# A graph layer's edge stage: the table fill issued from ScalarE, gathers 16 steps ahead, the rest two by two

**Profile.** How to read it: one execution, slowest core, us unless ns; L and a number is a source line. 1 busy time by engine, 2 the same in 40 slices (tenths; PEclk the granted TensorE clock), 3 DMA queues, 4 the chain that set the end, 5 groups by cost and what they waited for, 6 DMA issues and landing times.

```text
span 1350.2 us, 26020 instructions
## 1 busy us (share of the span) xinstructions
PE 1100.5 (82%) x5566; PEld 857.9 (64%) x5566; DVE 1133.1 (84%) x5128; ACT 915.0 (68%) x1967; POOL 1127.0 (83%) x1192
## 2 busy tenths in 40 slices
PE   0777567550007999999999999999999999999998
PEld 0777567550005777777777777777777777777775
DVE  4999666760008999999999999999999999999993
ACT  2444222310006888889888888988888898888885
POOL 5717888866656999999999999999999999999996
PEclk9888766775558999999999999999999999999999
DMA  8995444422321222222222222222222222222221
GB/s 287 401 381 132 73 87 75 73 28 25 27 19 50 94 71 93 74 89 86 77 93 70 93 73 90 85 78 93 70 93 74 89 83 80 93 70 93 75 81 39
DMA packets 85985, 130.30 MB, mean 97 GB/s; under 512 B 20318, under 2 KB 34023, under 8 KB 85944
## 3 DMA queue, kind: packets, MB, share of 16 engines
q1 hardware_dynamic: 65080, 117.00, 25.6%
q0 software_dynamic: 20864, 12.85, 7.0%
HBM read 71.47 MB, written 58.30 MB: 96 GB/s over the span
## 4 chain that ended last, share of the span: by engine, by line
DVE 51%; issue 25%; POOL 14%; DMA 5%; PE 2%; ACT 1%; DVEq 1%; SPq 0%; POOLq 0%; ACTq 0%
POOL aggregate_table L391 10%; DVE raw L774 6%; DVE w L805 5%; DVE z L831 5%; DVE raw L798 5%; DVE raw L749 5%; DVE y L733 4%; DMA aggregate_table<-sums,where_i 4%; POOL xs L377 3%; DVE x L744 3%; DVE mv L762 3%; DVE mv L787 3%; DVE mv L812 2%; DVE var L792 1%; DVE same L628 1%
## 5 line engine op out<-in xcount | busy, mean ns | idle before, releaser
L503 ACT ACTIVATE hT<-ps_h,bf_all 128x512 f32<-128x512 f32 x392 | 270.8, 692 | 7.0 <-PE ps_h L895 1.0
L407 POOL TENSOR_TENSOR hT_lo<-hT,hT_hi 128x512 fp32r<-128x512 f32 x196 | 246.6, 1280 | 3.3 <-ACT hT_hi L508 3.3
L391 POOL DMA_INDIRECT aggregate_table<-sums,where_i x100 | 163.8, 1638 | 91.7 <-issue 33.5
L439 POOL TENSOR_SCALAR xn<-x,r,nb 128x128 f32<-128x128 f32 x392 | 206.3, 538 | 19.8 <-POOL nb L433 19.8
L831 DVE SCALAR_TENSOR_TENSOR z<-w,r,tab 128x128 f32<-128x128 f32 x392 | 119.6, 364 | 102.4 <-DMA tab<-aggregate_table 102.1
L910 PE MATMUL ps_y<-hT,wf 128*128 128x512 f32 x392 | 200.4, 593 | 1.3 <-ACT hT L503 1.3
L424 POOL TENSOR_TENSOR r<-var,neg_half 128x8 f32<-128x8 f32 x98 | 162.8, 1661 | 17.9 <-DVE var L768 8.6
L895 PE MATMUL ps_h<-xT_hi,wf_hi 128*128 128x512 f32 x392 | 170.8, 436 | 1.0 <-DVE xT_lo L757 1.0
L895 PE MATMUL ps_h<-xT_lo,wf_hi 128*128 128x512 f32 x392 | 155.3, 396 | 0.0
L895 PE MATMUL ps_h<-xT_hi,wf_lo 128*128 128x512 f32 x392 | 154.5, 394 | 0.0
L877 PE MATMUL ps_zy<-ident,z 128*128 128x128 f32 x392 | 59.7, 275 | 110.5 <-DVE z L831 110.5
(11 more groups left out here) (116 smaller groups left out, 2882.3 us busy)
## 6 DMA issues: line engine op xcount, KB each, us to landing
aggregate_table<-fill_rows SPq DMA_DIRECT2D x25, 1024.0 KB, 12.9
xn<-x_dram SPq DMA_DIRECT2D x98, 256.0 KB, 2.9
tab<-aggregate_table SPq DMA_DIRECT2D x98, 256.0 KB, 2.7
out_dram<-y SPq DMA_DIRECT2D x98, 256.0 KB, 2.0
dst_row_i<-dst_dram SPq DMA_DIRECT2D x24, 256.0 KB, 4.2
attr<-edge_attr_dram SPq DMA_DIRECT2D x24, 256.0 KB, 5.0
xs<-x_dram,src_i POOLq DMA_INDIRECT x100, 4.7
aggregate_table<-sums,where_i POOLq DMA_INDIRECT x100, 3.3
```

The costliest lines, as they stand in the source:

```text
L391: nc.gpsimd.indirect_dma_start(table, bass.IndirectOffsetOnAxis(where_i[k][0:parts, j:j + 1], 0), sums[k][0:parts, j, :], None, compute_op ...
L407: nc.gpsimd.tensor_tensor(hT_lo[:, c, :], hT[:, c, :], hT_hi[:, c, :].bitcast(f32), ALU.subtract).then_inc(n_gelu_lo, 1)
L439: last_xn2 = nc.gpsimd.tensor_scalar(xn2[g.slot(2)][:, j, :], x2[g.slot(2)][:, j, :], r3[:, j:j + 1], nb3[:, j:j + 1], ALU.mult, ALU.add)
L503: nc.scalar.activation(hT[:, c, :], ps_h[c % 3][:, :], ACT.Gelu, bias=bf1_all[:, c:c + 1]).then_inc(n_gelu, 1)
```

**Timings so far.**

| | before |
|---|---|
| median of 3 runs | 1353.12 us (1352.47 to 1353.77) |
| the profiled execution, its own time | 1352.18 us |
| span of that profile | 1350.2 us |
| busy share: PE, DVE, ACT, POOL | 82%, 84%, 68%, 83% |
| fill: transfers, median issue to landing | 25 of 1 MB, 12.9 us |
| gathers, busy mean of one on POOL | 100, 1036 ns |
| scatters, busy mean of one on POOL | 100, 1638 ns |
| scatters, median issue to landing | 3.3 us |

**Computes.**

```python
h    = relu(layernorm(x))
xn   = layernorm(h) * g1 + b1
msg  = relu(xn[src] + edge_attr)                  # one row per edge
aggr = segment_sum(msg, dst, num_segments=50000)
t    = relu(((1 + eps_gin) * xn + aggr) @ Wg1 + bg1) @ Wg2 + bg2
x2   = h + t
f    = gelu((layernorm(x2) * g2 + b2) @ Wf1 + bf1) @ Wf2 + bf2
out  = x + (x2 + f)
```

**Change tried.** The 25 fills are issued by ScalarE ahead of its edge work, with no limit on how many are in flight and one semaphore for all. The gathers lead by 16 steps: the first 64 go out ahead of all scatters, the other 36 two at a time behind each step's scatters. The ring of gather buffers grows from 8 to 16; the additional buffers are tiles (`hT`, `res`) that only the node stage uses.

```diff
--- before.py
+++ after.py
@@ -118,15 +118,14 @@
         wf2_lo = sb("wf2_lo", [P, SPLIT, P], f32r)
 
 
-        LEAD = 12
-        ER, GR, SR = 4, 8, 12
-        FR = 4
+        LEAD = 16
+        ER, GR, SR = 4, 16, 12
+        SPREAD = 2
         src_i = sb("src_i", [P, STEPS, TILES], i32)
         dst_i = sb("dst_i", [P, STEPS, TILES], i32)
         dst_f = sb("dst_f", [P, STEPS, TILES])
         dst_row_i = [sb(f"dst_row_i{k}", [P, ROWS], i32) for k in range(ER)]
         attr = [sb(f"attr{k}", [P, TILES, P]) for k in range(ER)]
-        xs = [sb(f"xs{k}", [P, TILES, P]) for k in range(GR)]
         us = sb("us", [P, TILES, P])
         ws = sb("ws", [P, TILES, P])
         attr_b = sb("attr_b", [P, TILES, P])
@@ -188,6 +187,11 @@
         y = [sb(f"y{k}", [P, TILES, P]) for k in range(2)]
 
 
+        xs = [sb(f"xs{k}", [P, TILES, P]) for k in range(GR - HC - XR)]
+        xs += [hT[:, c, :].rearrange("p (j f) -> p j f", j=TILES) for c in range(HC)]
+        xs += res
+
+
         ps_zy = pb("ps_zy", [P, ROWS])
         ps_x = pb("ps_x", [P, ROWS])
         ps_g = pb("ps_g", [P, ROWS])
@@ -199,7 +203,7 @@
 
 
         params_in, weights_in, consts_set, ident_ready, prep = sem("params_in"), sem("weights_in"), sem("consts_set"), sem("ident_ready"), sem("prep")
-        bf1_folded, parts_ready, fill_ready, table_filled = sem("bf1_folded"), sem("parts_ready"), sem("fill_ready"), [sem(f"table_filled_{k}") for k in range(FR)]
+        bf1_folded, parts_ready, fill_ready, table_filled = sem("bf1_folded"), sem("parts_ready"), sem("fill_ready"), sem("table_filled")
 
         index_in, edge_in, gathered = sem("index_in"), [sem(f"edge_in_{k}") for k in range(ER)], [sem(f"gathered_{k}") for k in range(GR)]
         es_raw, es_mv, es_neg, es_u, es_raw2, es_mv2 = (sem(n) for n in ("es_raw", "es_mv", "es_neg", "es_u", "es_raw2", "es_mv2"))
@@ -291,27 +295,11 @@
                              dst[first:first + parts * TILES].rearrange("(o n) -> o n", o=1).to_broadcast([parts, parts * TILES])).then_inc(edge_in[k], 16)
                 sp.dma_start(attr[k][0:parts, :, :], edge_attr[first:first + parts * TILES, :].rearrange("(p j) f -> p j f", j=TILES)).then_inc(edge_in[k], 16)
 
-            def fill_table(part):
-
-                if part == 0:
-                    sp.wait_ge(fill_ready, 1)
-                if part >= FR:
-                    sp.wait_ge(table_filled[part % FR], 16 * (part // FR))
-                part_rows = TABLE // FILL_PARTS
-                there = table[part * part_rows:(part + 1) * part_rows, :].rearrange("(p r) f -> p (r f)", p=P)
-                runs = part_rows // P // FILL
-                sp.dma_start(there.rearrange("p (r n) -> p r n", r=runs),
-                             fill_rows[:, :].rearrange("p (o n) -> p o n", o=1).to_broadcast([P, runs, FILL * P])).then_inc(table_filled[part % FR], 16)
-
             load_indices()
             load_edges(0)
             load_edges(1)
-            part = 0
             for s in range(2, STEPS):
                 load_edges(s)
-                while part < min(FILL_PARTS, 3 * (s - 1)):
-                    fill_table(part)
-                    part += 1
                 if s == 9:
                     load_weights()
 
@@ -365,25 +353,23 @@
                                     base=0, pattern=[[1, P]], channel_multiplier=-1).then_inc(ident_ready, 1)
 
 
-            def gather_x(s):
+            def gather_x(s, j):
                 k, parts = s % GR, parts_of(s)
-                if s == 0:
+                if s == 0 and j == 0:
                     pool.wait_ge(index_in, 16 * 4)
-                if s >= GR:
+                if s >= GR and j == 0:
                     pool.wait_ge(es_raw, s - GR + 1)
                     pool.wait_ge(es_u, s - GR + 1)
                 nc.gpsimd.nop(nofuse=True)
-                for j in range(TILES):
-                    nc.gpsimd.indirect_dma_start(xs[k][0:parts, j, :], None, x,
-                                                 bass.IndirectOffsetOnAxis(src_i[0:parts, s, j:j + 1], 0)).then_inc(gathered[k], 16)
+                nc.gpsimd.indirect_dma_start(xs[k][0:parts, j, :], None, x,
+                                             bass.IndirectOffsetOnAxis(src_i[0:parts, s, j:j + 1], 0)).then_inc(gathered[k], 16)
 
             def scatter_sums(s):
                 k, parts = s % SR, parts_of(s)
                 pool.wait_ge(es_where, s + 1)
                 pool.wait_ge(es_out, s + 1)
                 if s == 0:
-                    for r in range(FR):
-                        pool.wait_ge(table_filled[r], 16 * len(range(r, FILL_PARTS, FR)))
+                    pool.wait_ge(table_filled, 16 * FILL_PARTS)
                 else:
                     pool.wait_ge(scattered, 16 * TILES * s)
                 nc.gpsimd.nop(nofuse=True)
@@ -391,12 +377,12 @@
                     nc.gpsimd.indirect_dma_start(table, bass.IndirectOffsetOnAxis(where_i[k][0:parts, j:j + 1], 0),
                                                  sums[k][0:parts, j, :], None, compute_op=ALU.add).then_inc(scattered, 16)
 
-            for s in range(LEAD):
-                gather_x(s)
+            for q in range(LEAD * TILES):
+                gather_x(q // TILES, q % TILES)
             for s in range(STEPS):
                 scatter_sums(s)
-                if s + LEAD < STEPS:
-                    gather_x(s + LEAD)
+                for q in range(LEAD * TILES + SPREAD * s, min(LEAD * TILES + SPREAD * (s + 1), STEPS * TILES)):
+                    gather_x(q // TILES, q % TILES)
 
 
             def low_part(g, c):
@@ -447,6 +433,14 @@
 
         @block.scalar
         def _(act):
+            act.wait_ge(fill_ready, 1)
+            part_rows = TABLE // FILL_PARTS
+            runs = part_rows // P // FILL
+            for part in range(FILL_PARTS):
+                there = table[part * part_rows:(part + 1) * part_rows, :].rearrange("(p r) f -> p (r f)", p=P)
+                nc.scalar.dma_start(there.rearrange("p (r n) -> p r n", r=runs),
+                                    fill_rows[:, :].rearrange("p (o n) -> p o n", o=1).to_broadcast([P, runs, FILL * P])).then_inc(table_filled, 16)
+
             def edge_period(stat, message, rows):
                 if message is not None:
```

**Effect.** The edit saved 2.5% of the run time.

| | before | after |
|---|---|---|
| median time | 1353.44 us (1352.47 to 1354.48, 4 runs) | 1319.24 us (1317.18 to 1319.96, 4 runs) |
| span of the profile | 1350.2 us | 1315.3 us |
| first scatter starts | 103.84 us | 93.88 us |
| step 18 starts scattering | 324.49 us | 294.32 us |
| first read of the table | 403.36 us | 368.97 us |

The ratio is 0.9745, with a 95% interval of [0.9728, 0.9762]: the kernel is 34 us faster. The node stage has kept its length, so the whole gain lies ahead of the first read of the table, 34.4 us earlier. It has three parts: the scatters start 10.0 us earlier, the first 18 steps take 200.4 in place of 220.7 us, and the last seven 74.7 in place of 78.9 us.

A forecast was written before the change was run, and what follows sets the result against it. GpSimd's queue, until the last scatter lands, was taken as the bound, with a later stage of unchanged length: start 96 + eighteen steps 187 + seven bare steps 79 = 362 us, 41 us earlier, so 1312 us, range 1302 to 1325.

The forecast's parts named there:

- The direction and the main cause: GpSimd's queue up to the first table read: 16 more gathers fill its idle time, end 41 us earlier; faster 0.93.
- The start: Before the first scatter: 64 gathers end at 94 us, the fill at about 92 to 100, scatters start at about 96.
- the cost of a step with two gathers: Eighteen scatter steps on GpSimd: gathers lie mostly in the landing wait, so 10.4 us each, 187 us in all.
- the rival, VectorE: Steps with two gathers: VectorE, 99% busy, holds up GpSimd's DMA descriptors, making landings late; from the experiments, no chance given.
- The last seven steps: Seven bare scatter steps on GpSimd, the short last step among them: 79 us, from 128.2 - 5 x 9.8.
- ScalarE: Fill issue on ScalarE: 25 issues may hold it 65 us, first sums at about 100 us, costing 5 to 10 us.
- The feared slow outcome: ScalarE held to about 90 us, edge arithmetic at 13.2 us a step, last scatter near 450: 1400 us; slower 0.04.
- The sum: First table read, after the last scatter lands: 96 + 187 + 79 = 362 us, 41 us earlier.

**Why the prediction was right, and where its sum was off.**

**The direction and the main cause.** The forecast was 1312 us, 41 us faster, because gathers would leave the chain of scatters that sets when the node stage can start. Measured were 1319.2 us, 34 us faster, and the cause holds: with the new order of the gathers alone the kernel took 1327.1 us, 27 us less than before; with the fill moved alone 1349.1 us, 5 us less. GpSimd's scatters run one step after the other, and each gather between them that does not fit into the wait for the landing lengthens that chain: 13 steps with four gathers took 13.2 us each, bare steps 9.8 us. The change leaves 36 gathers between scatters in place of 52, and lays them two by two into a wait that was there anyway: 2.6 us in a bare step, and two gathers take GpSimd 2 x 1.3 us.

**The start.** The forecast let the scatters start at about 96 us, behind 64 gathers and the fill. They started at 93.9 us: the gathers ended at 91.3 us, 1.28 us each, and the fill landed at 92.95 us, in place of 102.9 us before. In the kernel before, the 25th fill went out only at 95.8 us, 11.5 us behind the 24th, as ten loads of weights and a pair of edge loads stood between them on SyncE's queue; from ScalarE the last went out at 67.4 us. The 16 additional gathers were not free, though: with the fill moved alone it landed at 87.35 us.

**The step that failed: the cost of a step with two gathers.** It was put at 10.4 us, on the assumption that the last scatter of a step lands as fast as in the bare steps, behind two gathers. It was 11.1 us, 13 us more over 18 steps. In six of the 18 the last scatter landed 5.0 to 5.6 us after its start, where the others took 3.2 to 3.7 us, and GpSimd, done with its two gathers, waited. What held it up were transfers of SyncE issued just then, in most cases the next edge loads, two of 256 KB. With SyncE's loads held back until a step had landed, all 18 landings took 3.2 to 3.8 us, the 18 steps 192.6 in place of 200.4 us, and the kernel 1312.7 us, with VectorE as busy as in the changed kernel. With one of the two loads left out, the late landings shrank to 4.1 to 4.5 us (one run), but for one of 5.9 us behind four loads for the node stage. Four gathers behind a scatter hide such delays, two do not: with the fill moved alone and four gathers a step, steps whose last scatter landed after 5.5 to 6.4 us took 13.1 to 13.6 us, the rest but the last 13.0 to 13.7. In the kernel before, there was little to hide: from its third step with scatters on, SyncE issued nothing in the 3.3 us behind a last scatter.

The Trainium skill says in "DMA: Bandwidth & Descriptors", section "Issuing engines are not separate DMA queues", that transfers started by different engines run on the same 16 DMA engines and interleave. The trace agrees: between the start and the landing of one late scatter, SyncE's queue moved 0.52 MB beside 0.23 MB of GpSimd's. For the rival, VectorE, there is a rule too: the Trainium skill, "SBUF — State Buffer", section "SBUF: two separate sides", warns that certain VectorE operations lock GpSimd out while it writes DMA descriptors. The run with the loads held back doesn't show it: all landings were on time with VectorE busy for 49.23 of 50 us, and at the same work at the same times as in the changed kernel.

The other 5 to 6 us of the 13 are smaller things, which stay with the loads held back (10.6 us a step, and 11.4 to 11.7 us for the last two): the scatters of these steps took a median of 1.62 us, in bare steps 1.55 (VectorE is busy beside the first, but that it is the reason wasn't tested), and the last two steps with gathers, which fetch 53 rows in place of 128, took 1.6 us a gather and 11.4 us a step.

**The last seven steps.** They were put at 79 us, read from the kernel before, and took 74.7 us. In the kernel before, GpSimd pauses for 4.73 us between two scatters of the last step. The kernel that has only the fill moved pauses there too (4.71 us); those with the new order of the gathers do not. Why it pauses isn't settled.

**ScalarE.** The forecast doubted that ScalarE could issue 25 fills without being held, and put a price of 5 to 10 us on it. The doubt was well placed and well sized: 25 issues held it for 61.9 us (65 were estimated), and the first sums came at 90.6 us. That costs nothing directly, as the first scatter waits for the fill. The feared slow outcome, edge arithmetic at 13.2 us a step and 1400 us in all, did not come: it ran at 8.5 us a step. But the hold seems to cost something later. With the fill on SyncE and the gathers as changed, the edge arithmetic starts early and is ahead when the scatters begin: 11 of the 25 pairs of loads are still to come then, against 18 in the changed kernel. From about 170 us on it waits for gathers, which come behind the scatters (VectorE busy for 21 of 50 us between 200 and 250 us). Only two of its 18 landings were late (4.8 and 6.5 us), one pair of edge loads fell just behind a last scatter where four did in the changed kernel, and the 18 steps took 193.3 us. With ScalarE held until 69 us, the arithmetic ran at its own pace of 8.5 us a step until about 250 us, against scatter steps of 10.2 to 12.4 us, so that its loads slid across the scatters and met them again and again. So moving the fill, on top of the new gathers, started the scatters 15.3 us earlier (93.9 in place of 109.2 us), and lost 7 us of it in the steps. That the loads' rhythm is the reason is read from these two traces; no run set it alone.

**The sum.** 93.9 + 200.4 + 74.7 = 369.0 us for the first read of the table, against 96 + 187 + 79 = 362. The steps with two gathers were 13 us longer than forecast; that the sum was off by only 7 us is luck in part, as the start came 2.1 us and the last seven steps 4.3 us short, the latter by a pause that fell away without a known reason. What follows the first read took 946.3 us, as before (946.8 us).

**What to carry to other kernels.**

Where transfers that must follow each other set the time, put into their waits only as much other work as fits, and move the rest ahead of the chain. Such a wait is as long as the transfer's landing, and that depends on what other engines issue at that moment: lock large loads to the chain's own events, so that they go out when a link has just landed. When a change frees an engine from another's pace, look for what the two now collide on.

**What the hardware showed that was not expected.**

```profile
7.98 0.53 SPq L296 DMA_DIRECT2D attr<-edge_attr_dram  x1
...
17.42 1.83 SPq L296 DMA_DIRECT2D attr<-edge_attr_dram  x1
```

- A load of 53 partitions is slow, and holds up what is issued behind it. The last edge step's `attr`, less than half the bytes of the others, took 10.5 us to land in the kernel with the loads held back, where the median was 4.2 us. It did so in every trace that has it (9.7 to 10.5 us), and a scatter that met it landed after 6.4 to 6.5 us in place of 3.3 in four of the five. The Trainium skill, "DMA: Bandwidth & Descriptors", section "Why a DMA increments its semaphore by 16 and not by 1", has a rule that fits: a transfer is spread over the largest number of engines, up to 16, that divides the slowest dimension of both its ends, and 53 has no such divisor but 1. The trace agrees: where other loads report 16 parts landing, the two loads of the last edge step report one each (289.3 and 295.1 us), and of the four loads issued behind them 15 parts came on time and one 5 to 6 us late.
- Indirect transfers of 53 rows cost GpSimd more than those of 128: 2.7 us a scatter in place of 1.56, and 1.6 us a gather in place of 0.95 to 1.1.
